# A graph layer on one core: smaller first groups of edge rows, block positions read by twelves, and VectorE scaling the last ten supers

**Profiler page.** How to read it: one execution, slowest core, us unless ns; L and a number is a source line. 1 busy time by engine, 2 the same in 40 slices (tenths; PEclk the granted TensorE clock), 3 DMA queues, 4 the chain that set the end, 5 groups by cost and what they waited for, 6 DMA issues and landing times.

```text
span 394.6 us, 15699 instructions
## 1 busy us (share of the span) xinstructions
PE 338.9 (86%) x5756; PEld 287.8 (73%) x5756; DVE 345.0 (87%) x996; ACT 337.7 (86%) x967; POOL 227.3 (58%) x244
## 2 busy tenths in 40 slices
PE   3137699799998899999999999999999999999960
PEld 2025577588887788888888878888888888888750
DVE  6814689699999899999999999999999999999880
ACT  1024589799999899999999999999999999999960
POOL 5777777777773157676667776776676640010010
PEclk9999989999999999999999999999999999999995
DMA  5545677988898898898899998898799797664121
GB/s 107 126 71 93 134 147 160 244 169 193 223 207 172 190 216 170 183 225 181 185 192 204 204 193 179 190 245 164 173 235 201 163 253 156 151 182 134 48 83 32
DMA packets 164418, 66.86 MB, mean 169 GB/s; under 512 B 93997, under 2 KB 164338, under 8 KB 164338
## 3 DMA queue, kind: packets, MB, share of 16 engines
q1 hardware_dynamic: 153178, 59.62, 65.8%
q0 software_dynamic: 6272, 4.83, 9.1%
q10 hardware_dynamic: 4888, 1.38, 1.6%
HBM read 38.46 MB, written 27.33 MB: 167 GB/s over the span
## 4 chain that ended last, share of the span: by engine, by line
PE 33%; ACT 32%; POOL 11%; issue 10%; DVE 8%; DMA 3%; SPq 0%; ACTq 0%; POOLq 0%; DVEq 0%
PE bank L967 15%; ACT x_bytes L1036 11%; POOL rows L837 10%; ACT cat_t L991 7%; PE bank L909 7%; ACT std L1042 4%; PE bank L906 3%; PE bank L924 3%; ACT msg L998 3%; ACT cat L1019 3%; PE bank L960 2%; DMA out_dram<-ys 2%; DVE onehot L1199 1%; DVE sq_total L1217 1%; DVE ys L1174 1%
## 5 line engine op out<-in xcount | busy, mean ns | idle before, releaser
L837 POOL DMA_INDIRECT rows<-in_x_dram,src_cols x196 | 194.2, 991 | 58.2 <-issue 52.2
L1199 DVE TENSOR_SCALAR onehot<-node_of,cat 128x384 bf16<-128x384 f16 x260 | 80.5, 338 | 18.5 <-DMA cat<-edge_table 18.4
L967 PE MATMUL bank<-cat_t,w 128*128 128x384 f32 (+1 forms) x176 | 80.9, 542 | 11.3 <-ACT cat_t L991 5.0
L850 POOL TENSOR_TENSOR ys<-ys,rstd 128x432 f32<-128x432 f32 (+1 forms) x34 | 30.5, 897 | 99.4 <-DVE rstd L1223 99.4
L1036 ACT ACTIVATE x_bytes<-xs 128x864 bf16<-128x864 uint8 (+1 forms) x88 | 80.2, 911 | 7.6 <-DMA b1c<-in_L_gnn_b_dram 7.6
L1005 ACT ACTIVATE onehot_t<-bank 128x192 int32<-128x192 int32 (+1 forms) x261 | 67.6, 337 | 16.2 <-PE bank L946 16.2
L924 PE MATMUL bank<-msg,onehot 128*128 128x48 bf16 (+1 forms) x782 | 69.7, 184 | 8.1 <-DVE msg_low L1187 5.6
L946 PE MATMUL bank<-ident_b,onehot 128*128 128x128 bf16 (+1 forms) x782 | 58.9, 221 | 16.0 <-DVE onehot L1199 16.0
L909 PEld LDWEIGHTS bank<-x_bytes,onehot_t 128*128 128x128 bf16 (+1 forms) x782 | 57.0, 98 | 20.0 <-issue 19.9
L960 PE MATMUL bank<-w2c,hid_t 128*128 128x48 f32 x522 | 71.1, 272 | 0.0
L924 PE MATMUL bank<-msg_low,onehot 128*128 128x48 bf16 (+1 forms) x782 | 69.4, 183 | 0.4 <-issue 0.4
(11 more groups left out here) (103 smaller groups left out, 628.0 us busy)
## 6 DMA issues: line engine op xcount, KB each, us to landing
out_dram<-ys SPq DMA_DIRECT2D x43, 432.0 KB
xs<-in_x_dram SPq DMA_DIRECT2D x41, 432.0 KB
cat<-edge_table SPq DMA_DIRECT2D x261, 40.5 KB
edge_table<-rows SPq DMA_DIRECT2D x32, 243.0 KB
rows<-in_x_dram,src_cols POOLq DMA_INDIRECT x196
rows<-in_edge_attr_dram SPq DMA_DIRECT2D x28, 96.0 KB
xs<-in_x_dram ACTq DMA_DIRECT2D x2, 432.0 KB
rows<-in_edge_attr_dram ACTq DMA_DIRECT2D x1, 384.0 KB, 4.2
```

The source lines that it names most:

```text
L837: pool.indirect_dma_start(rows[:, t, 0:D], None, x[:, :], bass.IndirectOffsetOnAxis(ap=src_cols[:, t:t + 1], axis=0)).then_inc(xsrc_in[s], 16)
L967: pe.matmul(hid_ps[:, 0:blocks * P], w1[:, :], cat_t[:, v % SMALL, 0:blocks * P], start=True, stop=True).then_inc(hid_done, 1)
L1199: made = dve.tensor_scalar(onehot[:, v, k, 0:n * jj], nodes[:, 0:n * jj], float((first_block(g) + k) * BLOCK), cat[:, v, k, P:P + 1], ALU. ...
```

**Starting point.**

| what | value |
|---|---|
| median of 3 runs | 395.34 us (393.73 to 396.38) |
| the profiled execution, its time and its span | 396.66 us, 394.6 us |
| busy over the span: TensorE, VectorE, ScalarE, GpSimd | 338.9, 345.0, 337.7, 227.3 us |
| busy from 20 to 30 us: TensorE, VectorE, ScalarE, GpSimd | 3.13, 1.03, 2.87, 7.56 us |
| busy from 340 to 352 us: TensorE, VectorE, ScalarE | 11.77, 11.26, 11.93 us |
| load of the positions of 3, of 21 and of the next 24 blocks (L757) | 1.43, 4.75 and 1.46 us |
| one scaling of a full super: VectorE, GpSimd | 0.60, 0.91 us |
| one gather of 128 rows on GpSimd (L837), with 0.30 us of issue after it | 0.95 us |

**Reference program.**

```python
x_i = x[dst]
x_j = x[src]
tmp = jnp.concatenate([x_i, x_j, edge_attr], axis=1)
h = jax.nn.relu(tmp @ W1 + b1)
msg = h @ W2 + b2
out = jax.ops.segment_sum(msg, dst, num_segments=N_NODES)
...
x = _layernorm(x + out, axis=-1)
```

**Change tried.** The groups in which edge rows are stored end at tiles 4, 7, 9 and 12, then at every third tile up to 36, and after that at every sixth as before. The limit on how many edge rows a super may need (`reach`) follows these groups. Six semaphore slots stand for three. The positions of blocks 0 to 11 are loaded before the reads of super 0, those of blocks 12 to 23 after the reads of super 1 and the store that follows; from super 8 on 24 are loaded at a time as before. The attributes loaded at once at the start are those of 8 groups (24 tiles), the same number of tiles as the 4 groups before. GpSimd scales odd supers from 20 to 77 only; VectorE scales all of the last ten.

```diff
+POOL_LEFT = 10
 GROUP = 6
-GROUPS_FIRST = 1
+FINE_GROUP = 3
+FINE_TILES = 36
+FIRST_ENDS = (4, 7, 9, 12)
+ROW_SLOTS = 6
-EARLY_GROUPS = 4
+EARLY_GROUPS = 8
...
+    REACH = 6 * P
+    FIRST_REACH, FIRST_STEP = 4 * P, 320
+    ENDS = list(FIRST_ENDS) + list(range(FIRST_ENDS[-1] + FINE_GROUP, FINE_TILES + 1, FINE_GROUP))
+    ENDS += list(range(FINE_TILES + GROUP, EC - GROUP + 1, GROUP)) + [EC]
+    def reach_of(v):
+        return FIRST_REACH + v * FIRST_STEP if v < len(FIRST_ENDS) else REACH + v * STEP
+    def tiles_for(v):
+        return min(EC, -(-reach_of(v) // P))
     def groups_for(v):
-        return GROUPS_FIRST - (-v * BODY_GROUPS // BODY)
+        return 1 + min(q for q in range(NGROUPS) if ENDS[q] >= tiles_for(v))
...
         def by_pool(g):
-            return g >= POOL_FROM and g % 2 == 1
+            return POOL_FROM <= g < NS - POOL_LEFT and g % 2 == 1
...
-                    tiles = slice(q * GROUP, min((q + 1) * GROUP, EC))
-                    sp.wait_ge(xsrc_in[t], 16 * GROUP * r + 16 * (tiles.stop - tiles.start))
-                    sp.dma_start(table_v[:, tiles, :], rows[:, tiles, :]).then_inc(row_out[t], 16)
+                    sp.wait_ge(xsrc_in[q % ROW_SLOTS], gathers_of(q))
+                    sp.dma_start(table_v[:, tiles_of(q), :], rows[:, tiles_of(q), :]).then_inc(row_out[q % ROW_SLOTS], 16)
...
-                if g == 1 or g % LOADED == 0:
-                    load_firsts(g)
+                if g == 0:
+                    load_firsts(0, LOADED // 2)
+                elif g % LOADED == 0:
+                    load_firsts(g, LOADED)
...
                 for later in range(stored_for(g - 1) + 1 if g else 1, stored_for(g) + 1):
                     store_groups(later)
+                if g == 1:
+                    load_firsts(LOADED // 2, LOADED // 2)
```

More of the change, by code:

```diff
@@ L35 @@
 GROUP = 6
-GROUPS_FIRST = 1
+FINE_GROUP = 3
+FINE_TILES = 36
+FIRST_ENDS = (4, 7, 9, 12)
+ROW_SLOTS = 6
 STORE_AHEAD = 4
 ATTR_AHEAD = 6
-EARLY_GROUPS = 4
-ATTR_GROUPS = 1
+EARLY_GROUPS = 8
 X_EARLY = 4
@@ L438, in gnn_resnorm_kernel, with tiles_of, group_of, gathers_of @@
     assert NG * BG >= NB + 1 and N < FAR
-    NGROUPS = -(-EC // GROUP)
     ATTR_SLOTS = 3
-    BODY_GROUPS = BODY * BLOCK * SUPER * E // (N * P * GROUP)
-    assert BODY_GROUPS * GROUP * P * N == BODY * BLOCK * SUPER * E
-    def groups_for(v):
-        return GROUPS_FIRST - (-v * BODY_GROUPS // BODY)
-    STEP = GROUP * P * BODY_GROUPS // BODY
-    REACH = GROUP * P * GROUPS_FIRST
-    assert all(GROUP * P * groups_for(v) >= REACH + v * STEP for v in range(8 * BODY))
+    STEP = BLOCK * SUPER * E // N
+    assert STEP * N == BLOCK * SUPER * E
+    REACH = 6 * P
+    FIRST_REACH, FIRST_STEP = 4 * P, 320
+    ENDS = list(FIRST_ENDS) + list(range(FIRST_ENDS[-1] + FINE_GROUP, FINE_TILES + 1, FINE_GROUP))
+    ENDS += list(range(FINE_TILES + GROUP, EC - GROUP + 1, GROUP)) + [EC]
+    NGROUPS = len(ENDS)
+    def reach_of(v):
+        return FIRST_REACH + v * FIRST_STEP if v < len(FIRST_ENDS) else REACH + v * STEP
+    def tiles_for(v):
+        return min(EC, -(-reach_of(v) // P))
+    def groups_for(v):
+        return 1 + min(q for q in range(NGROUPS) if ENDS[q] >= tiles_for(v))
+    def tiles_of(q):
+        return slice(ENDS[q - 1] if q else 0, ENDS[q])
+    def group_of(t):
+        return min(q for q in range(NGROUPS) if ENDS[q] > t)
+    def gathers_of(q):
+        return 16 * sum(ENDS[k] - tiles_of(k).start for k in range(q % ROW_SLOTS, q + 1, ROW_SLOTS))
     edge_table = nc.dram_tensor("edge_table", (ROWS, ROW), F32, kind="Internal").ap()
@@ L570, in gnn_resnorm_kernel @@
         row_in = [sem(f"row_in{s}") for s in range(BODY)]
-        xsrc_in = [sem(f"xsrc_in{s}") for s in range(BODY_GROUPS)]
-        row_out = [sem(f"row_out{s}") for s in range(BODY_GROUPS)]
+        xsrc_in = [sem(f"xsrc_in{s}") for s in range(ROW_SLOTS)]
+        row_out = [sem(f"row_out{s}") for s in range(ROW_SLOTS)]
         ends_floated = sem("ends_floated")
@@ L710, in attr_slot @@
             def attr_slot(q):
-                return q // ATTR_GROUPS % ATTR_SLOTS
+                return q % ATTR_SLOTS
             def new_attributes(g):
                 for q in new_groups(g):
-                    if q < EARLY_GROUPS or q % ATTR_GROUPS:
+                    if q < EARLY_GROUPS:
                         continue
[L719 to L725, removed]
+                    done, tiles = attr_in[attr_slot(q)], tiles_of(q)
+                    load_attributes(sp, tiles.start, min(tiles.stop, WHOLE), done)
+                    attr_loaded[attr_slot(q)] += 16
+                    if tiles.stop > WHOLE:
                         sp.dma_start(rows[0:ETAIL, WHOLE, D:D + DE], edge_attr[WHOLE * P:E, :]).then_inc(done, 16)
[L727 to L730, removed]
+                        attr_loaded[attr_slot(q)] += 16
+                    attr_counts[q] = attr_loaded[attr_slot(q)]
             def new_groups(g):
-                return range(min(groups_for(g - 1), NGROUPS) if g else 0, min(groups_for(g), NGROUPS))
+                return range(groups_for(g - 1) if g else 0, groups_for(g))
             def stored_for(g):
@@ L740, in store_groups @@
             def store_groups(g):
-                for q in range(min(groups_for(g - 1), NGROUPS) if g else 0, min(groups_for(g), NGROUPS)):
-                    r, t = divmod(q, BODY_GROUPS)
+                for q in new_groups(g):
                     if q == 0:
@@ L747, in store_groups, with load_firsts @@
                         sp.wait_ge(attr_in[attr_slot(q)], attr_counts[q])
-                    tiles = slice(q * GROUP, min((q + 1) * GROUP, EC))
-                    sp.wait_ge(xsrc_in[t], 16 * GROUP * r + 16 * (tiles.stop - tiles.start))
-                    sp.dma_start(table_v[:, tiles, :], rows[:, tiles, :]).then_inc(row_out[t], 16)
-            def load_firsts(g):
+                    sp.wait_ge(xsrc_in[q % ROW_SLOTS], gathers_of(q))
+                    sp.dma_start(table_v[:, tiles_of(q), :], rows[:, tiles_of(q), :]).then_inc(row_out[q % ROW_SLOTS], 16)
+            def load_firsts(g, supers):
                 b = g * SUPER
-                supers = 1 if g == 0 else LOADED - 1 if g == 1 else LOADED
                 count = min(supers * SUPER, NB - b)
@@ L771, in load_edges @@
                 for q in new_groups(g):
-                    r, t = divmod(q, BODY_GROUPS)
-                    sp.wait_ge(row_out[t], 16 * (r + 1))
+                    sp.wait_ge(row_out[q % ROW_SLOTS], 16 * (q // ROW_SLOTS + 1))
                 for k in range(shape_of(g)[1]):
@@ L827, in _ @@
             pool.wait_ge(const_base, 2)
-            pool.iota(reach_i[:, :], pattern=[[STEP, NG * BG // SUPER]], base=REACH - P, channel_multiplier=0).then_inc(consts, 1)
+            fine = len(FIRST_ENDS)
+            pool.iota(reach_i[:, 0:fine], pattern=[[FIRST_STEP, fine]], base=FIRST_REACH - P, channel_multiplier=0).then_inc(consts, 1)
+            pool.iota(reach_i[:, fine:], pattern=[[STEP, NG * BG // SUPER - fine]], base=REACH + fine * STEP - P,
+                      channel_multiplier=0).then_inc(consts, 1)
             pool.affine_select(out=shift[:, :], in_=shift[:, :], pattern=[[-1, P]], compare_op=ALU.not_equal,
@@ L832, in gather_xsrc @@
             def gather_xsrc(t):
-                group, s = t // GROUP, t // GROUP % BODY_GROUPS
-                if t % GROUP == 0 and group >= BODY_GROUPS:
-                    pool.wait_ge(xsrc_in[s], 16 * GROUP * (group // BODY_GROUPS))
+                q = group_of(t)
+                s = q % ROW_SLOTS
+                if t == tiles_of(q).start and q >= ROW_SLOTS:
+                    pool.wait_ge(xsrc_in[s], gathers_of(q - ROW_SLOTS))
                 pool.indirect_dma_start(rows[:, t, 0:D], None, x[:, :], bass.IndirectOffsetOnAxis(
                     ap=src_cols[:, t:t + 1], axis=0)).then_inc(xsrc_in[s], 16)
-            def tiles_for(v):
-                return min(EC, GROUP * GROUPS_FIRST - (-v * GROUP * BODY_GROUPS // BODY))
             def scale(g):
@@ L875, in _ @@
             turn_ends(0, src_turned)
-            pe.wait_ge(consts, 8)
+            pe.wait_ge(consts, 9)
             pe.wait_ge(dst_floated, 1)
@@ L982, in _ @@
             act.wait_ge(src_in, 64)
-            load_attributes(act, 0, EARLY_GROUPS * GROUP, early_attr_in)
+            load_attributes(act, 0, ENDS[EARLY_GROUPS - 1], early_attr_in)
             for g in range(0, X_EARLY, PAIR):
@@ L1115, in _ @@
             note(dve.tensor_scalar(first_clamped[:, :], first_row[:, :], 0.0, float(LAST), ALU.max, ALU.min))
-            dve.wait_ge(consts, 7)
+            dve.wait_ge(consts, 8)
             note(dve.tensor_copy(reach[:, :], reach_i[:, :]))
```

**Predicted.** The prediction took ScalarE to set the steady pace (11.93 us busy of 12), leaving early idle time and a little at the end to win. It summed 395.3 - 3.5 + 0.3 = 392.1 us, range 389.0 to 395.2 us.

**Outcome.** Change in run time: -1.6%.

The changed kernel took 389.73 us (median; 388.64 to 390.88), the kernel before 395.86 us beside it: a ratio of 0.9839, 95% interval 0.9801 to 0.9877, so 6.1 us or 1.6% faster. Medians here are of all executions; ratios and their intervals leave out executions more than 1.5% above the fastest of the same kernel. The profiled execution took 388.64 us with a span of 386.7 us, 7.9 us less than the span before.

What follows compares the result with a forecast made beforehand.

Steps and rivals of the forecast that it cites:

- a gain of 3.5 us at the start: Start of the kernel: of 4 to 5 us won upstream, about 3.5 us pass the first output store.
- a net loss of 0.3 us from the scaling: Last ten supers scaled on VectorE: some 0.6 us lost, about 0.3 us won back at the end.
- 0.6 us lost over ten, 0.3 us won back at the end: Last ten supers: VectorE's added scaling costs some 0.6 us in all, and the end wins back about 0.3 us.
- The loss of 0.6 us on VectorE: Scaling adds about 0.6 us per odd super; two supers rise from 7.5 to 8.1 us against ScalarE's 7.7.
- Super 1 was to start about 5 us sooner: Super 1's 8.7 us wait: storing 7 tiles instead of 12 and reading positions ahead starts it about 5 us sooner.
- some 5 us apart: Supers 2 to 4 each wait for their own small store, leaving about 1 us of lead by super 5.
- 4 to 5 us of the waits for edge rows: Before the first output store: about 1 us kept by super 5, plus later edge-row waits of about 3.5 us.
- a second limit: First output store, held behind the store of tiles 36 to 41, lets VectorE go on at 72.4 us.
- the gathers keep their pace: Gathers stay at 1.25 us each; less crowded DMA shortens only the last gather, 1 to 2 us, and output store, 1 to 3.
- About 3.5 us of the early lead: From the start past the first output store: about 3.5 us of the 4 to 5 us won upstream pass.

**Why the prediction was right in its range and wrong in its cause.**

The measured 389.73 us lies within the forecast range of 389.0 to 395.2 us, 0.7 us from its lower end and 2.4 us under the forecast of 392.1 us. The direction was right; "faster by over 1%", which came, had been given 0.40 and "within 1%" 0.55. The sum was built from a gain of 3.5 us at the start and a net loss of 0.3 us from the scaling. The runs show nearly the reverse: 0 to 2 us from the start and nearly 6 us from the scaling. That the total fell in the range is luck, two errors that partly cancel.

The main cause of the outcome: GpSimd's queue ends with a drain that takes 7.82 us in the kernel before and 9.29 us in the changed one. As long as GpSimd scales the last odd super, the drain starts behind the last work, at 386.5 of 394.6 us; the other engines' queues have drained by 388.6, and 5.7 us pass with only GpSimd's drain left. With the last ten supers scaled on VectorE it runs from 352.6 to 361.9 us beside the other work, and the stretch from the last scaling to the end shrinks from 9.1 to 3.5 us. Three runs show it. With only this part of the change put into the kernel before, the ratio was 0.9850, as for the whole change (0.9839, and 0.9873 when measured again). With everything else changed and GpSimd scaling to the end, it was 0.9987. With everything changed and GpSimd, which had no scaling left to do, merely waiting for VectorE's last scaling before it ended, it was 1.0015.

Point by point:

- The scaling of the last ten supers on VectorE was put at "0.6 us lost over ten, 0.3 us won back at the end". This is the step that failed, a term mis-sized because what lies behind the last scaling was left out of it: with that part alone put into the kernel before, the time fell by 1.5% or about 5.9 us (399.72 to 393.86 us). The trace before held the clue. The last scaling ended at 385.5 and the span at 394.6 us, and the forecast put nothing to those 9.1 us but the 0.3 for a faster last scaling. They became 3.4 us.
- The loss of 0.6 us on VectorE did not show: from the start of super 77 to the end of the last scaling took 44.4 us before and 44.1 us with only the scaling moved. Its working does not hold together either: VectorE's load for two supers was said to rise from 7.5 to 8.1 us against ScalarE's 7.7, which over five pairs would be 2.0 us. VectorE's busy time late in the kernel before, 11.26 of 12 us, gives 7.2 and 7.8 us instead, and these would give the 0.6.
- Super 1 was to start about 5 us sooner: right, its reads of edge rows were issued 5.8 us sooner. The reads of supers 2 to 4 were to follow "some 5 us apart": 3.7, 4.1 and 4.9 us, a little less. In all, 4 to 5 us of the waits for edge rows were to go; 4.6 us went.
- The lead was to meet a second limit, the first output store, which stands behind the store of tiles 36 to 41 in the sync engine's order. That was right: VectorE's wait for it grew from 3.0 to 4.4 us. The 3.3 us by which super 8 started earlier, against 3.5 us in the sum, came about in another way than forecast. The gather landed 1.9 us faster, as forecast (1 to 2 us). But the output store took only 0.6 us less (1 to 3 us forecast), a load of x between the stores took 0.7 us longer to issue, and the gather started 1.6 us sooner, where the forecast had said that the gathers keep their pace and only these two durations can shrink. That this term came near 3.5 us is in part luck.
- About 3.5 us of the early lead were to pass through to the end: not shown, and mostly not so. In four traces with the changed start, leads over the kernel before of 3.3, 2.2, 2.4 and 1.5 us at super 8 had become 2.8, 1.2, 0.4 and none at super 16 (for the last three the kernel before is taken from another chip's trace). Only in the first, on the chip of its kernel before, were 2.3 us left at the end of the last scaling. With the drain hidden in both, the whole change (0.9839 and 0.9873) and the scaling alone (0.9850) differ by nothing that can be measured. With the drain bare in both, the 0.9987 of the changed kernel whose GpSimd scales to the end holds a drain longer by 1.47 us, or 0.4%; without that the early part would be worth about 0.5%, 2 us. So an estimate of its worth is somewhere between nothing and 2 us.

Where the lead goes is only partly settled. Behind the wait for the first output store TensorE's granted clock fell in the changed kernel: TensorE was busy for 0.23 us of the 4 from 68 to 72 us, and from 72 to 76 us the granted clock was 0.60 on average, a mix of two levels, 1.2 and 2.4 GHz; when the kernel was run again it was 0.50 there, the lower level throughout. The rows of the changed kernel (busy us of TensorE, its weight loads, VectorE, ScalarE, GpSimd; granted clock; DMA share; GB/s):

```profile
68.00:72.00 4.00, 0.23 (x9) 0.16 (x7) 2.86 (x9) 1.13 (x4) 3.09 (x3) 1.00 1.03 221
72.00:76.00 4.00, 4.00 (x47) 3.66 (x45) 4.00 (x13) 3.21 (x10) 2.91 (x4) 0.60 1.12 251
```

In the kernel before, TensorE was busy for 1.45 us from 72 to 76 us and the clock stayed at 1.00 from 60 to 88 us. The Trainium skill, "TensorE: Matmul & The Clock Gate", Part 1, names two states of the gate, an idle one at 1.2 GHz and a busy one at 2.4 GHz; the fall to 0.60 and 0.50 behind a stretch with little TensorE work agrees. The stretch from super 8 to super 16 took 31.4 us in the changed kernel and 32.0 us when run again, against 31.0 us before, so 0.5 to 1.1 us of the lead went there.

The wait and the clock's fall behind it are not the whole loss. With the first output store issued at 57.61 instead of 63.64 us the wait at super 8 vanished, and the clock stayed at 1.00 from 60 to 80 us. Still the 3.0 us won were gone two supers on, to a wait of 1.8 us for edge rows and of 1.9 us for the next output store; only then did the clock fall, to 0.66 on average from 84 to 88 us. The DMA engines were full (share 1.01 to 1.07) from 70 to 82 us in the kernel before, in both traces of the changed kernel and in this one. That full DMA engines turn a lead into other waits is what this one trace suggests; no run with less traffic there was made.

**What to carry to other kernels.**

Compare the end of the last useful work with the end of the span, and read each queue's closing DRAIN: here 9.1 us lay behind the last scaling, and most of them were one engine's drain. An engine with a long drain should get its last work early, even if a busier engine must take that work over. A lead won at the start counts only as far as it passes the stretch behind it; in the one trace with a wait of 4.3 us taken away in front of full DMA engines, it came back as other waits.

**What was not expected of the hardware.**

GpSimd's drain is constant to 2 ns for one program: 7.821 to 7.822 us in the kernels built on the old code, 9.291 to 9.292 us in those built on the new, whether it began at 352.6 or at 389.5 us, and whether GpSimd had just scaled or had only waited. The other engines' drains took 0.05 to 0.08 us. What GpSimd does in it, and why the changed code needs 1.47 us more, stays open; the changed code has twice the semaphore slots for its gathers, but so have other things changed.

One load of block positions into registers took 4.75 us for 21 values right behind a store and an attribute load, in the kernel before. The other loads of 21 or 24 values took 1.46 to 2.03 us in the same trace, the last of them, at 331.1, again with 21 values. The loads of 12 in the changed kernel took 1.30 and 0.91 us. Its time is not set by the number of values alone.
